# Ranks after the mixture, and GpSimd's later scatters tied to TensorE's steps

**Profiler page.** One profiled execution on the slowest core, in us unless ns is written; L12 is line 12 of the kernel. 1 busy time (PEld: TensorE's weight loads), 2 busy tenths in 40 slices (PEclk: granted clock), 3 DMA queues, 4 the chain that ended last, 5 costly groups with the idle time before them and its releaser, 6 DMA issues. The chain is left out here.

```text
span 827.4 us, 26292 instructions
## 1 busy us (share of the span) xinstructions
PE 756.5 (91%) x8408; PEld 585.6 (71%) x8408; DVE 689.6 (83%) x2993; ACT 571.0 (69%) x1209; POOL 473.7 (57%) x504
## 2 busy tenths in 40 slices
PE   3899999999999997999999999997799999999960
PEld 2566666666666664667767767766799999999960
DVE  3889898988989896888888888977589888889965
ACT  2777777777777764688888898855566666666630
POOL 3445554444455601124777777776577777777770
PEclk9999999999999996999999999989899999999995
DMA  9100001000000002001111111113233443347738
GB/s 251 54 25 26 23 22 44 22 22 22 22 22 22 2 2 66 1 11 33 49 44 57 47 43 56 47 56 91 56 88 96 112 112 100 100 126 218 210 97 304
DMA packets 62211, 57.95 MB, mean 70 GB/s; under 512 B 10320, under 2 KB 52099, under 8 KB 62115
## 3 DMA queue, kind: packets, MB, share of 16 engines
q1 hardware_dynamic: 44547, 34.25, 15.5%
q0 software_dynamic: 8640, 17.84, 6.3%
q10 hardware_dynamic: 8928, 4.70, 2.0%
HBM read 32.74 MB, written 24.02 MB: 69 GB/s over the span
## 5 line engine op out<-in xcount | busy, mean ns | idle before, releaser
L1123 POOL DMA_INDIRECT contributions<-v_heads,d_token x142 | 143.2, 1008 | 45.3 <-issue 30.4
L1848 PE MATMUL bc_bank<-d_xT,d_w 128*128 128x128 f32 x1136 | 152.3, 277 | 0.3 <-DVE b_hidden L1365 0.2
L1115 POOL DMA_INDIRECT sorted_rows<-r_send,r_slots x128 | 126.6, 989 | 42.3 <-issue 40.9
L1848 PEld LDWEIGHTS bc_bank<-d_xT,d_w 128*128 128x128 f32 x1136 | 139.8, 194 | 0.7 <-issue 0.6
L1617 ACT ACTIVATE b_hidden<-bc_bank 128x256 f32<-128x256 f32 x142 | 54.6, 384 | 78.9 <-PE bc_bank L1848 78.2
L494 POOL TENSOR_SCALAR a_k_heads<-a_kT,first 128x512 f32<-128x512 f32 x60 | 93.2, 1571 | 0.8 <-ACT a_kT L547 0.8
L1624 ACT COPY d_w<-w 128x512 f32 x142 | 87.0, 613 | 2.6 <-issue 0.4
L571 ACT ACTIVATE a_probs<-a_scores 128x1024 f32<-128x1024 f32 x64 | 65.6, 1025 | 29.4 <-PE a_scores L673 29.3
L578 ACT COPY a_probsT<-a_probsT_bank 128x512 f32<-128x512 f32 x128 | 74.8, 584 | 13.8 <-PE a_probsT_bank L690 13.2
L412 DVE TENSOR_REDUCE a_neg_max<-a_scores 128x16 f32<-128x1024 f32 x64 | 78.1, 1220 | 7.1 <-PE a_scores L663 5.8
L690 PE MATMUL a_probsT_bank<-first,a_probs 128*128 128x128 f32 x512 | 80.2, 279 | 2.2 <-ACT a_probsT L578 0.3
(11 more groups left out here) (212 smaller groups left out, 1863.8 us busy)
## 6 DMA issues: line engine op xcount, KB each, us to landing
d_rows<-sorted_rows SPq DMA_DIRECT2D x142, 65.0 KB
X<-in_x SPq DMA_DIRECT2D x16, 256.0 KB, 3.1
b_hidden<-contributions SPq DMA_DIRECT2D x8, 512.0 KB, 4.9
b_weighted<-contributions SPq DMA_DIRECT2D x8, 512.0 KB
out_x<-X ACTq DMA_DIRECT2D x16, 256.0 KB
ctxT<-in_ctx_T SPq DMA_DIRECT2D x16, 192.0 KB, 3.0
c_ctxT<-in_ctx_T SPq DMA_DIRECT2D x16, 192.0 KB
contributions<-v_heads,d_token POOLq DMA_INDIRECT x142
```

The costliest lines, as they stand in the source:

```text
L1115: pool.indirect_dma_start(dispatch.rows, bass.IndirectOffsetOnAxis(ap=slots[n % 2][:, k, j:j + 1], axis=0), send[n % 2][k][:, j, :], None) ...
L1123: pool.indirect_dma_start(dispatch.contributions, bass.IndirectOffsetOnAxis(ap=token[:, t % KEEP:t % KEEP + 1], axis=0), shares[t % KEEP], ...
L1848: last = pe.matmul(uv[m % 2][:, bass.ts(i, P)], w12[m % 3][:, bass.ts(i, P)], xT[m % 4][:], start=True, stop=True)
```

**Timings so far.**

| What | Value |
|---|---|
| times of the kernel, three runs | 829.88, 833.81, 1253.66 us (median 833.81) |
| the profiled execution: its time, its span | 829.18 us, 827.4 us |
| mean granted TensorE clock | 0.968 |
| busy share of the span | PE 91%, DVE 83%, ACT 69%, POOL 57% |
| fused loop, 330 to 560 us: busy of 230 us | PE 222.56, DVE 195.82, ACT 186.72, POOL 147.72; clock 0.98 |
| tail, 577 to 601 us: busy of 24 us | PE 18.15, DVE 15.33, ACT 14.03, POOL 13.59; clock 0.86 |
| sparse stage, 601 to 801 us: busy of 200 us | PE 198.16, DVE 174.98, ACT 124.69, POOL 153.72; clock 1.00 |
| end, 801 to 827.4 us: busy of 26.4 us | PE 0.00, DVE 10.81, ACT 0.00, POOL 3.72 |

**Computes.**

```python
x = x + tanh(g_xattn[0]) * L0_xattn(layernorm(x), ctx)
x = x + tanh(g_ffn[0])   * L0_ffn(layernorm(x))       # 6 experts, evaluated densely
x = x + tanh(g_xattn[1]) * L1_xattn(layernorm(x), ctx)
x = x + tanh(g_ffn[1])   * L1_ffn(layernorm(x))       # 8 experts, 2 chosen for a token

def L1_ffn(x, Wg, W1, W2, W3):
    top_vals, top_idx = top_k(x @ Wg, 2)
    weights = sum over the two of softmax(top_vals) * onehot(top_idx)
    return sum over e of weights[e] * ((silu(x @ W1[e]) * (x @ W2[e])) @ W3[e])
```

**Change tried.** On TensorE, in each step of the fused loop, `mix` of group i-3 now stands before `rank` of group i-6, and in the tail `rank(13)` stands after the queries and values of group 15. On VectorE `chosen1(13)` stands before `inverse_sums(14)`. On GpSimd the loop ends with the fused loop's own steps, and what came after is written out: each scatter now also waits until TensorE has done a given sparse step, up to two of them on a step in the tail, then one on a step, with one step in eight taking two until a delay of 10 steps is worked off. The scatters of groups 14 and 15 stand between other shares than before. Nothing is computed differently.

```diff
-            def keep_shares(b):
-
-                tiles = range(4 * b, min(4 * b + 4, DTILES))
-                for t in tiles:
-                    wait_alone(pool, share_ready, t + 1)
-                    pool.indirect_dma_start(dispatch.contributions, bass.IndirectOffsetOnAxis(ap=token[:, t % KEEP:t % KEEP + 1], axis=0),
-                                            shares[t % KEEP], None).then_inc(kept[b % 8], 16)
+            def after_step(step):
+
+                wait_alone(pool, ends_mm, min(step, DTILES + OUT - 1) + 1)
+
+            def scatter_paced(n, steps):
+                for i, step in enumerate(steps):
+                    after_step(step)
+                    scatter(n, (i,))
+
+            def keep_share(t, step):
+
+                wait_alone(pool, share_ready, t + 1)
+                after_step(step)
+                pool.indirect_dma_start(dispatch.contributions, bass.IndirectOffsetOnAxis(ap=token[:, t % KEEP:t % KEEP + 1], axis=0),
+                                        shares[t % KEEP], None).then_inc(kept[t // 4 % 8], 16)
...
-            for i in range(G + 6):
+            for i in STEPS:
                 spread_deviation(ln2, i - 5)
-                if i == G + 4:
-                    keep_shares(0)
-                if i == G + 5:
-                    keep_shares(1)
-                    keep_shares(2)
                 scatter(i - 6, (0, 1))
                 deviation1(i - 3)
                 scatter(i - 6, (2, 3))
@@ -1138,8 +1141,17 @@
                 scatter(i - 6, (4,))
                 number_rows(i - 5)
                 scatter(i - 6, (5, 6, 7))
-            for b in range(3, BLOCKS):
-                keep_shares(b)
+            spread_deviation(ln2, 14)
+            number_rows(14)
+            scatter_paced(13, (0, 0, 1, 1, 2, 2, 3, 3))
+            spread_deviation(ln2, 15)
+            number_rows(15)
+            scatter_paced(14, (6, 6, 7, 8, 8, 9, 10, 10))
+            for t, step in enumerate((11, 12, 12, 13, 14, 14)):
+                keep_share(t, step)
+            scatter_paced(15, (15, 16, 16, 17, 18, 18, 19, 20))
+            for t in range(6, DTILES):
+                keep_share(t, t + OUT + 1 + max(0, 10 - (t - 6) // 8))
             blocks_kept(pool, BLOCKS)
...
+            chosen1(13)
             inverse_sums(14)
-            chosen1(13)
             add_attended(14)
...
                 transpose_weights(i - 2)
+                mix(i - 3)
                 rank(i - 6)
-                mix(i - 3)
                 make_queries(i - 4)
...
             attend(14)
-            rank(13)
             make_queries(15)
             make_values(15)
+            rank(13)
             scores(15)
```

**Predicted.** TensorE was taken to bound the kernel. Mixture first (1 to 2 us), tail (about 0.5) and paced scatters (3) summed to about 5 us off the profiled 829.2; forecast 826 us, range 819 to 835.

**Outcome.** New time over old: 1.047, so slower.

The changed kernel is slower: 876.97 us median of 10 executions (866.03 to 896.15) against 829.9 us of before (10 executions). The ratio of 1.047 (95% interval 1.0433 to 1.0507) compares only the faster executions of the changed kernel, 866 to 873 us at mean clocks of 0.922 to 0.930, with those of before, while the profiled one, 884.58 us at 0.909 (span 882.8), is one of the longer ones.

A forecast was written before the change was run, and what follows sets the result against it.

The forecast's parts named there:

- the clock would stay: Fused loop: no term for a change of TensorE's clock; only its idle time and what follows its last matmul counted.
- VectorE's wait for the ranks is absorbed: Fused loop: VectorE's wait of about 1.2 us a step disappears in its 16.0 us wait in 14 for the scores.
- the strongest way to slower: Fused loop: ranks 2.9 us later, VectorE's 1.2 us wait lengthens all 14 steps, about 846 us; chance of slower 0.05.
- the mixture ahead of the ranks brings 1 to 2 us: Fused loop: fills TensorE's 0.5 us gap a step, but most returns waiting for ScalarE's keys; 1 to 2 of 6 us.
- the premise that TensorE, busy 97% of the loop, sets its pace: Fused loop: TensorE bounds the kernel, so only its idle time and what follows its last matmul can shorten the run.
- the tail brings 0.5 us: Tail, 577 to 601 us: of 5.9 us idle, waits for ScalarE and VectorE hardly change; about 0.5 us gained.
- the paced scatters 3 us at the end: Sparse stage's end: one scatter a TensorE step leaves two after the last step, last starting near 801.8; 3 us less.

**Why the prediction was wrong.**

The forecast was 826 us, within 2% of before; measured were 876.97 us against 829.9. The main cause: with the mixture ahead of the ranks the fused loop loses TensorE's clock. In the profiled execution the granted clock from 330 to 560 us is 0.82 instead of 0.98, steps that lose it take 20.4 to 20.9 us instead of 15.4, and the sparse stage starts 54.6 us later. With the ranks put back first, and all else of the change kept, the loop ran at 1.00 and the kernel took 831.2 us; with the two lines swapped in the kernel before and nothing else it took 866 and 884 us.

**That the clock would stay.** The sum took every duration in the loop from rows at full clock and asked only which waits move. This is the step that failed: the clock was a term put at nothing without a reason. TensorE's busy share even rose (224.6 of 230 us against 222.6); the busy time got longer because the matmuls ran at half speed for about 10 us of a step. A step of that execution that kept its clock took 16.0 us, with the same waits of TensorE.

**That VectorE's wait for the ranks is absorbed.** It was named as the strongest way to slower, at 1.2 us a step and 846 us in all. VectorE did wait about 1 us a step (10.3 us in 10), and its wait before the maxima of the scores shrank from 16.0 to 2.6 us, so by the totals it was absorbed. But the new wait fell ahead of the variance of the routed rows, and the old one had stood behind it. What hangs on the variance (GpSimd's deviation, ScalarE's rows, ScalarE's copy of b_xnT) came about 1 us late, and TensorE's run of transposes and small matmuls grew from 3.1 to 3.9 us. A step so costs 0.6 us more where the clock holds, and where it falls it falls right behind that longer run. With VectorE's row numbers put behind that variance, and the mixture still first, the clock was 0.98, the steps took 15.43 us and the kernel 834.5 us.

**That the mixture ahead of the ranks brings 1 to 2 us.** The mechanism was right and the size was nil. In that same kernel with the variance first, nothing of the gap ahead of the ranks was left, yet its steps are as long as before's (15.44 us): the weight loads of the hidden units wait for ScalarE's keys longer, 10.5 us in 12 steps against 6.2. The gap was never TensorE's to win: with 0.4 us of small matmuls added to each step of the kernel before, the gap closed and the steps that kept the clock still took 15.4 to 15.6 us. So the premise that TensorE, busy 97% of the loop, sets its pace was wrong by about that much; which chain over the other engines sets 15.4 us wasn't tried.

**That the tail brings 0.5 us and the paced scatters 3 us at the end.** With the ranks first and the rest of the change in place the ratio is 1.0027 (0.9997 to 1.0056): no gain. The forecast took one scatter per TensorE step as a pace that GpSimd keeps. The wait only sets how early a scatter may go, and GpSimd was late already: its scatters still follow each other at 1.27 us up to the end, and in the profiled execution after it stood idle 6.1 us for a variance and 2.2 us for a TensorE step in the tail. Its last scatter starts 5.6 us after the last share instead of 4.3 us; with the ranks first it is 6.9 us.

What stays open is what exactly lets the clock fall. It follows the long run of transposes and small matmuls (the narrow work), but not in every step: the same order with the same waits held the clock in some steps and lost it in others, and executions of the changed kernel range from 866 us at a mean clock of 0.929 to 896 us at 0.901. The time scatters by 3.5% with it, where before's scattered by less than 1% but for its first execution. Idle gaps of TensorE are not needed for a fall: with the gaps of the narrow work closed by added small matmuls the kernel took 868.25 us. With one dense matmul of the hidden units moved into the middle of the narrow work the loop ran at 1.00 and the kernel took 840.32 us, which fits the length of the narrow run as the cause but doesn't prove it, since that edit moved waits as well.

**What to carry to other kernels.**

When a matmul's result feeds an engine that works in program order, look at what stands behind that wait, not at whether the wait's total is absorbed somewhere: here 1 us on VectorE moved from behind a variance to ahead of it. A gap on a nearly full TensorE is worth closing only if the step gets shorter by it, and not if the next wait grows by as much: read the waits of the weight loads behind it first. And before moving dense matmuls in a loop, look at the granted clock and at the narrow work that they stood next to: the price of a fall (4.4 to 4.9 us a step) was many times the 0.5 us that was to be won.

**What the runs showed of the hardware.**

TensorE's clock fell to half with hardly any idle time around it: with the second spreading matmul of each step done three times in the changed kernel, narrow work without any wait of TensorE ended in a fall, and with the same added to the kernel before the clock fell in a stretch where TensorE was busy 14.95 of 15 us. It held at 1.00 in a loop where TensorE stood idle 0.73 us in each step, with one dense matmul of the hidden units moved into the middle of the transposes and small matmuls. So the busy share in the profile didn't tell which loop would keep its clock (97.6% busy at 0.82 in the changed kernel, 95.7% at 1.00 with the dense matmul moved).

The Trainium skill, TensorE: Matmul & The Clock Gate, section "A second HAM failure mode: psum-queue depth-cycling", tells of a kernel whose frequent small pauses between groups of matmuls let the clock swing between its two levels. The swing is in this trace too (1.00 and 0.50 within most steps of the changed kernel's loop), with pauses of 0.20 and 0.29 us; that pauses are what it needs is not borne out here, for the reasons just given.
